# Second convolution in two 64-row halves, transposes in 64-row halves, units of two tiles

**Profiler page.** One profiled execution on the slowest core, in us unless ns is written; L12 is line 12 of the kernel. 1 busy time (PEld: TensorE's weight loads), 2 busy tenths in 40 slices (PEclk: granted clock), 3 DMA queues, 4 the chain that ended last, 5 costly groups with the idle time before them and its releaser, 6 DMA issues.

```text
span 1304.3 us, 23571 instructions
## 1 busy us (share of the span) xinstructions
PE 1285.9 (99%) x6672; PEld 703.8 (54%) x6782; DVE 1268.5 (97%) x1548; ACT 1201.9 (92%) x2171; POOL 9.3 (1%) x15
## 2 busy tenths in 40 slices
PE   7999999999999999999999999999999999999998
PEld 5555555555555555555555555555555555555553
DVE  5999999999999999999999999999999999999997
ACT  6999999999999999999999999999999999999997
POOL 2000000000000000000000000000000000000000
PEclk9999999999999999999999999999999999999999
DMA  9599999999999999999999999999999999999976
GB/s 348 180 322 324 326 322 323 318 318 321 326 328 318 329 307 322 326 321 329 319 323 321 315 324 321 329 318 326 319 314 323 322 329 324 319 324 313 321 271 244
DMA packets 208302, 411.66 MB, mean 316 GB/s; under 512 B 7328, under 2 KB 7456, under 8 KB 208288
## 3 DMA queue, kind: packets, MB, share of 16 engines
q1 hardware_dynamic: 208288, 411.49, 94.0%
HBM read 205.94 MB, written 205.52 MB: 315 GB/s over the span
## 4 chain that ended last, share of the span: by engine, by line
PE 96%; ACT 2%; DVE 1%; issue 1%; DMA 0%; SPq 0%; ACTq 0%
PE ps L548 53%; PE ps L516 26%; PE ps L527 14%; PE ps L546 2%; ACT x_sb L340 1%; ACT ps L330 1%; DMA x_sb<-x 0%; ACT xT L308 0%; DVE s_sb L458 0%; DVE ps L439 0%; ACT s_sb L324 0%; ACT r_sb L316 0%; SPq L230 0%; PE ps L496 0%; PE ps L488 0%
## 5 line engine op out<-in xcount | busy, mean ns | idle before, releaser
L458 DVE SCALAR_TENSOR_TENSOR s_sb<-r_sb,const_sb,s_sb 128x880 f32<-128x880 f32 (+13 forms) x992 | 988.0, 1035 | 5.1 <-ACT s_sb L324 4.9
L548 PE MATMUL ps<-w_sb,s_sb 128*128 128x512 f32 x1568 | 810.4, 599 | 6.3 <-DVE s_sb L458 0.6
L516 PEld LDWEIGHTS ps<-const_sb,x_sb 128*128 128x128 f32 x3136 | 392.0, 142 | 415.3 <-issue 371.6
L340 ACT ACTIVATE x_sb<-ps 128x512 f32<-128x512 f32 x784 | 480.2, 613 | 51.1 <-PE ps L548 38.2
L516 PE MATMUL ps<-const_sb,x_sb 128*128 128x128 f32 x3136 | 474.8, 275 | 8.5 <-DMA x_sb<-x 4.6
L308 ACT COPY xT<-ps 128x512 f32<-128x512 f32 x784 | 468.1, 598 | 9.1 <-PE ps L516 9.1
L439 DVE TENSOR_TENSOR ps<-x_sb,bias_sb 128x512 f32<-128x512 f32 x519 | 359.4, 693 | 17.1 <-ACT x_sb L340 17.1
L548 PEld LDWEIGHTS ps<-w_sb,s_sb 128*128 128x128 f32 x1568 | 257.5, 190 | 86.6 <-issue 73.6
L316 ACT ACTIVATE r_sb<-ps,work_sb 128x448 f32<-128x448 f32 x224 | 162.3, 725 | 37.5 <-PE ps L527 34.5
L527 PE MATMUL ps<-xT,const_sb 128*32 128x448 f32 x1792 | 191.7, 545 | 0.0
L330 ACT COPY ps<-x_sb 128x512 f32<-128x512 f32 x265 | 160.7, 607 | 0.2
(11 more groups left out here) (42 smaller groups left out, 16.0 us busy)
## 6 DMA issues: line engine op xcount, KB each, us to landing
x_sb<-x SPq DMA_DIRECT2D x111, 1024.0 KB, 8.4
out<-x_sb SPq DMA_DIRECT2D x111, 1024.0 KB, 5.2
x_sb<-x SPq DMA_DIRECT2D x111, 768.0 KB, 8.8
out<-x_sb SPq DMA_DIRECT2D x111, 768.0 KB, 7.5
out<-x_sb SPq DMA_DIRECT2D x7, 256.0 KB, 2.4
x_sb<-x SPq DMA_DIRECT2D x2, 512.0 KB, 5.5
x_sb<-x SPq DMA_DIRECT2D x3, 256.0 KB, 3.5
w_sb<-L_conv_w SPq DMA_DIRECT2D x1, 256.0 KB, 8.5
```

Of the source, the lines that this page charges most:

```text
L340: nc.scalar.activation(x_sb[:, i % RING, t], o_ps[out_bank(t)], ACT.Relu).then_inc(out_ready, 1)
L458: nc.vector.scalar_tensor_tensor(dst, rows_of(r_sb, a + dr, b + dr, dc), par[:, tap_column(dr, dc):tap_column(dr, dc) + 1], dst, ALU.mult, ...
L516: last = nc.tensor.transpose(t_ps[t_buffer(i, t)][:, b * P:(b + 1) * P], x_sb[:, i % RING, t, b * P:(b + 1) * P], ident)
L548: nc.tensor.matmul(o_ps[out_bank(t)], s_sb[:, at:at + P], w2_sb[:, :], start=False, stop=True, skip_group_check=True).then_inc(c2_done, 1)
```

**Timings so far.**

| what | value |
|---|---|
| median time (three runs) | 1306.43 us |
| span of the profiled execution | 1304.3 us |
| PE busy | 1285.9 us (99%), 6672 matmul instructions |
| PE weight loads busy | 703.8 us (54%), 6782 instructions |
| DVE busy | 1268.5 us (97%) |
| ACT busy | 1201.9 us (92%) |
| DMA | 411.66 MB, 316 GB/s, 94.0% of 16 engines' span |
| chain that ended last | PE 96%, ACT 2%, DVE 1%, issue 1% |
| of it, by line | second convolution L548 53%, transposes L516 26%, first convolution L527 14% |
| granted TensorE clock | 0.999 of full speed |

**Task.**

```python
# x: (32, 56, 56, 512) float32, C = 512, B = 128 middle channels, G = 8 groups
h = group_conv1x1(x, w1, b1)             # per group: 64 channels in, 16 out
h = relu(bn(h, ...bn1))
h = channel_shuffle(h, 8)                # (8, 16) -> (16, 8)
h = bn(depthwise3x3(h, dw_w, dw_b), ...bn2)
h = bn(h, ...bn3)
h = bn(group_conv1x1(h, w2, b2), ...bn4) # per group: 16 channels in, 64 out
out = relu(x + h)
```

**Modification.**

- The work of a chunk is grouped in four units: tiles 0-1, 2-3, 4-5 and 6. Seeds, copies to `xT` and output ReLUs handle a unit in one instruction (up to 1024 elements per partition, across two PSUM banks). Odd units are seeded by ACT and even ones by DVE. The outputs have two sets of two banks; the transposes have one set of two banks, so a unit's transposes wait until the unit before has been copied.
- The middle channels are reordered so that the second convolution splits into two independent matmuls of 64 rows and 256 output columns, on the upper and the lower 64 rows of the PE array, into different banks. The bias matmuls split the same way, and so do the transposes: 8 for each tile, with 64 rows in and 64 columns out, instead of 4.
- With the new order each group of 32 middle channels draws on two blocks of 128 input channels, so the first convolution sums two matmuls for each of its four column groups, and its parts are of 512 and 384 pixels. ACT's instruction order in a step is the same but for the centre tap, which now follows the output ReLU of unit 0.

```diff
-HALF_ROWS = CHUNK // W // 2
-HALF = HALF_ROWS * W
+ROWS = CHUNK // W
+C1_PARTS = [(0, 4 * P), (4 * P, CHUNK)]
...
-T_BUFS, OUT_BANKS = 2, 4
 FIRST_PARTS = [(0, 1), (1, 2), (2, 3), (3, 5), (5, TILES)]
 PARTS = [(0, 4), (4, TILES)]
-BIAS_ROWS = [0, 64, 96]
-THREE_ACT_SEEDS = [1, 2]
-ACT_SEEDS = [[2, 4, 6] if i in THREE_ACT_SEEDS else [2, 5] for i in range(RING)]
-TAKEN_OVER = 2
+UNITS = [(0, 2), (2, 4), (4, 6), (6, TILES)]
+SETS = 2
+ACT_SEEDS = [1, 3]
+HALVES = 2
+N2 = C // HALVES
+K2 = P // HALVES
...
-        xT = sb("xT", [P, 2, KC, CHUNK])
+        xT = sb("xT", [P, 2, TILES, KC, P])
...
-        t_ps = [ps[:, k] for k in range(T_BUFS)]
-        c_ps = [ps[:, T_BUFS + e, 0:HALF] for e in range(2)]
-        o_ps = [ps[:, T_BUFS + 2 + k] for k in range(OUT_BANKS)]
+        t_ps = ps[:, 0:HALVES].rearrange("p h (t k x) -> p h t k x", t=2, k=KC)
+        c_ps = [ps[:, 2 + e, 0:hi - lo] for e, (lo, hi) in enumerate(C1_PARTS)]
+        o_ps = ps[:, 4:8].rearrange("p (s h) f -> p s h f", s=SETS)
...
+        def o_unit(u):
+            lo, hi = UNITS[u]
+            return o_ps[:, u % SETS, :, 0:(hi - lo) * N2].rearrange("p h (t c) -> p h t c", c=N2)
+        def x_unit(i, u):
+            lo, hi = UNITS[u]
+            return x_sb[:, i % RING, lo:hi].rearrange("p t (h c) -> p h t c", h=HALVES)
+        def units_until(loop, i, u):
+            return (loop * RING + i) * len(UNITS) + u + 1
+        def seeds_until(loop, i, u):
+            return (loop * RING + i) * len(UNITS) // 2 + u // 2 + 1
...
-            def copy_xt(loop, i, t):
-                n = (loop * RING + i) * TILES + t
-                act.wait_ge(t_done, n + 1)
-                nc.scalar.copy(xT[:, i % RING % 2, :, t * P:(t + 1) * P],
-                               t_ps[t_buffer(i, t)].rearrange("p (k m) -> p k m", m=P)).then_inc(xt_ready, 1)
+            def copy_xt(loop, i, u):
+                lo, hi = UNITS[u]
+                act.wait_ge(t_done, units_until(loop, i, u))
+                nc.scalar.copy(xT[:, i % RING % 2, lo:hi].rearrange("p t k (h x) -> p h (t k) x", h=HALVES),
+                               t_ps[:, :, 0:hi - lo].rearrange("p h t k x -> p h (t k) x")).then_inc(xt_ready, 1)
...
-            def seed(loop, i, t):
-                wait(act, out_ready, (loop * RING + i) * TILES + t - before_in_bank(t) + 1)
-                nc.scalar.copy(o_ps[out_bank(t)], x_sb[:, i % RING, t]).then_inc(seeded_act, 1)
-            def seed_if_ours(loop, i, t):
-                i, t = i + t // TILES, t % TILES
-                if not (isinstance(loop, int) and loop == LOOPS and i == 0) and t in seeded_by("scalar", loop, i):
-                    seed(loop, i, t)
-            def relu_out(loop, i, t):
-                act.wait_ge(c2_done, (loop * RING + i) * TILES + t + 1)
-                nc.scalar.activation(x_sb[:, i % RING, t], o_ps[out_bank(t)], ACT.Relu).then_inc(out_ready, 1)
+            def seed(loop, i, u):
+                wait(act, out_ready, units_until(loop, i, u - SETS))
+                nc.scalar.copy(o_unit(u), x_unit(i, u)).then_inc(seeded_act, 1)
+            def relu_out(loop, i, u):
+                act.wait_ge(c2_done, units_until(loop, i, u))
+                nc.scalar.activation(x_unit(i, u), o_unit(u), ACT.Relu).then_inc(out_ready, 1)
...
+                        if u + 1 in ACT_SEEDS:
+                            seed(loop, i - LAG, u + 1)
+                        relu_out(loop, i - LAG, u)
+                    if u == 0 and chunk_exists(loop, i, 1) and not (isinstance(loop, int) and RING * loop + i < LAG):
                         centre_tap(loop, i - 1)
...
+            def seed(loop, i, u):
...
+                bias = bias_sb[:, :].rearrange("p (h o c) -> p h o c", h=HALVES, o=1).broadcast_to([P, HALVES, hi - lo, N2])
+                nc.vector.tensor_tensor(o_unit(u), x_unit(i, u), bias, ALU.add).then_inc(seeded_dve, 1)
...
+            def transpose_unit(loop, i, u):
+                lo, hi = UNITS[u]
+                wait(pe, xt_ready, units_until(loop, i, u - 1))
+                for t in range(lo, hi):
+                    if isinstance(loop, int) and loop == 0 and i == 0:
+                        if t in [lo for lo, hi in FIRST_PARTS]:
+                            pe.wait_ge(first_loaded[[lo for lo, hi in FIRST_PARTS].index(t)], 16)
+                    elif t in [lo for lo, hi in PARTS]:
+                        part = [lo for lo, hi in PARTS].index(t)
+                        pe.wait_ge(loaded[i % RING][part], 16 * (loop + 1 - (i % RING == 0)))
+                    if t == lo and not isinstance(loop, int):
+                        pe.sem_inc(t_begun, 1)
+                    for b in range(KC):
+                        for h in range(HALVES):
+                            at = slice(h * K2, (h + 1) * K2)
+                            last = nc.tensor.transpose(t_ps[:, h, t - lo, b], x_sb[at, i % RING, t, b * P:(b + 1) * P],
+                                                       ident[at, at])
                 last.then_inc(t_done, 1)
             def conv1(loop, i):
                 n = loop * RING + i
-                pe.wait_ge(xt_ready, (n + 1) * TILES)
+                pe.wait_ge(xt_ready, (n + 1) * len(UNITS))
                 wait(pe, r_ready, 2 * n)
-                for e in range(2):
-                    for k in range(KC):
-                        last = nc.tensor.matmul(c_ps[e][2 * MID * k:2 * MID * (k + 1)], w1_sb[:, k],
-                                                xT[:, i % RING % 2, k, e * HALF:(e + 1) * HALF], start=True, stop=True)
+                for e, (lo, hi) in enumerate(C1_PARTS):
+                    for j in range(2):
+                        for q in range(2 * HALVES):
+                            h, k = q // 2, q % 2 * 2 + j
+                            last = nc.tensor.matmul(c_ps[e][2 * MID * q:2 * MID * (q + 1)], w1_sb[:, k, h],
+                                                    xT[:, i % RING % 2, lo // P:hi // P, k], start=j == 0, stop=j == 1)
                     last.then_inc(c1_done, 1)
-            def conv2(loop, i, t):
+            def conv2(loop, i, u):
                 n = loop * RING + i
                 j = i % RING
-                if t in (0, TILES - 1):
-                    chunks = range(min(RING, j + 1 + (t == TILES - 1)))
+                if u in (0, len(UNITS) - 1):
+                    chunks = range(min(RING, j + 1 + (u > 0)))
                     pe.wait_ge(tapped_late, (loop + i // RING) * pieces(range(RING), LATE_TAPS) + pieces(chunks, LATE_TAPS))
-                at = (i % RING) * CHUNK + t * P
-                if t in seeded_by("vector", loop, i):
-                    pe.wait_ge(seeded_dve, seeds_until("vector", loop, i, t))
+                lo, hi = UNITS[u]
+                if u in ACT_SEEDS:
+                    pe.wait_ge(seeded_act, seeds_until(loop, i, u))
+                    if isinstance(loop, int) and loop == 0 and i == 0 and u == ACT_SEEDS[0]:
+                        pe.wait_ge(split, 4 + 3 * HALVES)
+                    for h in range(HALVES):
+                        at = slice(h * K2, (h + 1) * K2)
+                        rows = bias3[at, :].rearrange("p (o c) -> p o c", o=1).broadcast_to([K2, hi - lo, N2])
+                        nc.tensor.matmul(o_unit(u)[:, h], ones3[at, :], rows, start=False, stop=False,
+                                         skip_group_check=True)
                 else:
-                    pe.wait_ge(seeded_act, seeds_until("scalar", loop, i, t))
-                    if isinstance(loop, int) and loop == 0 and i == 0 and t == ACT_SEEDS[0][0]:
-                        pe.wait_ge(split, 5)
-                    nc.tensor.matmul(o_ps[out_bank(t)], ones3[:, :], bias3[:, :], start=False, stop=False,
-                                     skip_group_check=True)
-                nc.tensor.matmul(o_ps[out_bank(t)], s_sb[:, at:at + P], w2_sb[:, :], start=False, stop=True,
-                                 skip_group_check=True).then_inc(c2_done, 1)
+                    pe.wait_ge(seeded_dve, seeds_until(loop, i, u))
+                for t in range(lo, hi):
+                    px = j * CHUNK + t * P
+                    for h in range(HALVES):
+                        at = slice(h * K2, (h + 1) * K2)
+                        last = nc.tensor.matmul(o_unit(u)[:, h, t - lo], s_sb[at, px:px + P], w2_sb[at, :], start=False,
+                                                stop=True, skip_group_check=True)
+                last.then_inc(c2_done, 1)
...
+    place = [(h * 8 + d) * GROUPS + g for h in range(HALVES) for g in range(GROUPS) for d in range(MID // HALVES)]
+    before = [g * MID + h * 8 + d for h in range(HALVES) for g in range(GROUPS) for d in range(MID // HALVES)]
...
+    w1 = np.zeros((P, KC, HALVES, 2 * MID), np.float32)
+    for g in range(GROUPS):
+        for h in range(HALVES):
+            w1[g % 2 * CIN:(g % 2 + 1) * CIN, g // 2, h, g % 4 * 8:(g % 4 + 1) * 8] = \
```

(121 more changed lines are left out.)

52 lines of the change are left out of this document (24 added, 28 removed).

**Forecast.** PE was taken to bound the kernel before; after, a 5.1 us head where ACT waits plus 7.95 us of ACT's order make 13.05 us a chunk, 1504 us with 42 us of ramps; forecast 1500 us, between 1390 and 1630.

**After the run.** The kernel now needs 20.8% more time.

The changed kernel takes 1576.92 us (median of four runs, 1575.78 to 1579.64) against 1305.51 us for the kernel before: a ratio of 1.208, with a 95% interval of 1.2061 to 1.2099, 271 us slower.

The account below looks back on a forecast made before the run.

Parts of the forecast that it names:

- the sum of 1504 us: Whole kernel: 112 chunks of 13.05 us and 42 us of ramps come to 1504 us.
- PE's work falls, from 11.27 to about 10.2 us a chunk: PE, each chunk: second convolution 6.0 to 3.0 us, first 1.71 to 3.4, transposes unchanged; about 10.2 us with the bias.
- ACT's work is 10.5 us a chunk: ACT, each chunk: copies, ReLUs, seeds and centre tap sum to about 10.5 us; longer instructions save little.
- ACT waits at the step's head: Step's head: 5.1 us from the last unit's copy through the last `relu_r`, in which ACT has 2.5 us of work.
- the transposes of unit 0: PE at the step's head: 1.0 us, taken as unchanged, with half-size matmuls but twice as many.
- the first convolution, 3.4: PE at the step's head: the matmuls double, from 1.71 to 3.4 us, before the last `relu_r` can come.
- the rest of ACT's order: ACT after the head: seeds, ReLUs, centre tap, copies and 0.1 us of waiting, 7.95 us in all.
- The latencies and the last ReLU of the head: End of the step's head: 0.25 us of latencies and 0.45 us for the last `relu_r`.
- variant with transposes twice as fast: Whole kernel, if PE's transposes ran twice as fast: about 1440 us.
- nearly 1690: Whole kernel, if loads made PE's transposes twice as slow: nearly 1690 us.
- The base of 11.27 us a chunk and 42 us of ramps: Kernel before: 71 chunks in 800 us give 11.27 us each; 112 are 1262 us, and 42 us are ramps.

**Why the prediction was right, and where its sum was not.**

The changed kernel is slower than the one before: 1576.9 against 1305.5 us. The main cause of the slowdown is the doubled first convolution together with the instructions that the change adds on PE. With the loop placed so that PE keeps it, the changed kernel took 1436.9 us instead of 1576.9: 140 us are instruction fetches. With the second of the two input blocks that the first convolution now sums left out besides, it took 1276.6 us (one run; it computes only half of that convolution): 160 us more are that block. What is left of the change, with the halves and the larger units, which no run takes apart, is 29 us faster than the kernel before. 140 + 160 - 29 = 271 us, the measured loss.

**The forecast was 1500 us, slower, and the time was 1577 us.** The direction was right for the reason given, that work taken off PE buys nothing once ACT stands still at the head of each step. That the sum of 1504 us came so near is in part luck, since two errors oppose each other. Steps of 12.40 us on average, with the instruction fetches gone, instead of 13.05 take 73 us off; start and end of the kernel, 49 us instead of 42, put 7 us on, which gives the 1438 us of the profiled execution without fetches. The fetches, put at nothing, add 140 us.

**PE's work falls, from 11.27 to about 10.2 us a chunk.** This was right: with the fetches gone PE was busy for 1101.9 us, 9.8 us a chunk. Second convolution and transposes on 64 rows overlap. The former takes 0.97 us for two tiles instead of 2 x 0.86. With the transposes put back on 128 rows two tiles took 1.00 us instead of 0.64, and the kernel 1510.5 us, 74 us more than the one on 64 rows with its fetches gone. The Trainium skill, TensorEngine Tiling (Array Packing), section Overview, gives up to 2x for dimensions of 64 or less. The traces agree with 1.8x for the second convolution (1.72 / 0.97) and 1.6x for the transposes (1.00 / 0.64). PE's busy share fell from 99% to 72%, and the time rose all the same.

**ACT's work is 10.5 us a chunk.** This was right: an ordinary step of 12.26 us less its 1.78 us of waiting is 10.48 us.

**ACT waits at the step's head, until PE has done unit 0's transposes and the whole first convolution; a chunk takes 13.05 us.** The mechanism was right and the size too large. An ordinary step took 12.26 us, with 1.78 us of waiting (0.40 for the transposes, 0.87 and 0.51 for the two parts of the first convolution), where the prediction had 5.1 - 2.5 = 2.6 us. The terms that were mis-sized are the transposes of unit 0, taken as unchanged at 1.0 us and measured at 0.64; the first convolution, 3.4 against 3.15 us start to start; and the rest of ACT's order, 7.95 against 7.5 us. The latencies and the last ReLU of the head went the other way, 0.70 against 0.95 us. The prediction's variant with transposes twice as fast, about 1440 us, looks like a hit beside the 1436.9 us measured without fetches, but the transposes were 1.6 times as fast and the other terms were off too. Its "nearly 1690" for transposes twice as slow does not follow from its sum, where 1.0 us more a chunk gives 1504 + 112 = 1616 us. The wait is made by the second block: without it both waits before the ReLUs vanished and the step fell to 10.78 us. Moving one of ACT's seeds of 0.94 us into the wait brought the kernel without fetches from 1436.9 to 1369.5 us, not the 90 to 110 us hoped for, since PE's queue at that point, first convolution and then second, became the next thing that ACT waited for, for 0.37 us.

**The base of 11.27 us a chunk and 42 us of ramps** (start and end of the kernel) was read from a count of 71 bursts of matmuls in 800 us. The first of them starts at 300.24 us and the last at 1098.75 us, and between 71 starts lie 70 distances: 11.41 us, which leaves 26.4 us of ramps (1304.3 - 112 x 11.41).

**The step that failed is one that was missing.** Nothing was said of the number of instructions, though the prediction itself said that the first convolution doubles its matmuls and the transposes are twice as many. PE's loop over seven chunks grew to some 1900 instructions, 1680 of them matmuls and weight loads, and fetched nine packets of 16.4 KB at each return to its start. At each of the 14 returns PE then stood for 8.1 us on average (in one of them for 7.19 us, and for 1.34 us in the middle of the first convolution), and did the next matmuls at a low clock (granted 0.53), 10.2 us lost in all. With the same loop begun at a block's start, so that it touches eight, the packets of the instruction queue fell from 139 to 14 and the long steps vanished; begun 200 instructions into a block they were back, with 140 packets, at 1578.3 us. The Trainium skill, Runtime: NRT & Kernel Launch, section Instruction fetch mechanics, tells of blocks of 16 KiB or 256 instructions, of room for 2048 instructions on PE, and that a taken branch to a target outside a window of two pages must wait for a fetch. The traces agree on the first two: 2.28 MB in 139 packets are 16.4 KB each, eight blocks stay and nine do not. On the window they do not: PE's loop of eight blocks went back 14 times with 14 packets in the whole run, so for PE the measurement says otherwise.

**What to carry to other kernels.**

When a change takes work from the fullest engine, lay out one step in the order of the engine that is next, and look for the place where it stands in line behind a burst of the first. A burst that doubles can turn into waiting there, whatever the busy shares say: here it grew from 1.71 to 3.21 us, and ACT's wait behind it from 0.28 to 1.38 us a step. And when matmuls become smaller and more, count the instructions of the loop: if the count is near what PE keeps (eight blocks of 256 here), look at the instruction queue's packets and at the idle time that the page puts to "issue" ahead of the loop's first matmuls, 113.9 us here, and place the loop's head or shorten its body before judging the idea. The share of "issue" in the chain does not tell: it was 27% with the fetches and 23% without.

**What was not expected of the hardware.**

- A loop of some 1900 PE instructions cost 140 us more or not by where it began. In the long step the instruction queue moved a packet that took 2.7% of 16 engines over 2 us, about 0.9 us, yet PE stood for 7.19 us, with the DMA engines at 100% in that stretch. The packet began at about 668.6 us, 4 us after ACT's last copy, and PE went on at 671.29 us, nearly 2 us after it had landed; what filled either time is open. Whether the fetch waited behind the data transfers was not tested.
- The idle time has a second price: the granted clock was 0.53 in the 4 us after the 7.19 us, and 16 of the first convolution's matmuls took 3.63 us there, where all 32 take 3.21 us in an ordinary step. With the fetches gone the clock still fell to 0.50 in some ordinary steps, behind a wait of PE of 1.67 us in the one looked at, and 10 of 65 steps took about 13.0 us instead of 12.26. With the transposes put back on 128 rows, or with ACT's seed moved, none of the 91 steps did.
- With one block left out of the first convolution the DMA engines moved 337 GB/s at a busy share of 99%, against 322 GB/s at 96.4% in the steady part before.
